# The split of wo moved to ScalarE and GpSimd, two quarters of x split a step later, and the first three ropes interleaved, in an attention and feed-forward layer

## The diff under test

ScalarE writes `woH` and GpSimd `woL` at the head of step 0 of section 0; VectorE did both in step 1, a quarter behind each of four units. `wo` is loaded into `Oc` in place of the tail of `Qs`, and the first load of attention output into `Oc` waits for the split. VectorE takes the high parts of x quarters 2 and 3 of the next batch at units 0 and 1 of step 4, no longer at units 9 and 10 of step 3. Of the three first tiles, the products of each are interleaved with the rest and low parts of the tile before; the second tile ropes in `xraw`, and ScalarE's queue issues the three DMAs that stack its middle and low parts.

```diff
--- before.py
+++ after.py
@@ -69,7 +69,7 @@
 PROJECT_AT = (3, 5, 7, 8)
 TURN = {1: 0, 3: 1}
 ROPES = {1: 3, 2: 4, 4: 5, 5: 6, 6: 7}
-SPLIT_X = {(2, 10): (0, 1), (3, 9): (2,), (3, 10): (3,)}
+SPLIT_X = {(2, 10): (0, 1), (4, 0): (2,), (4, 1): (3,)}
 FIRST = ((K_TILE, 0), (0, 1), (1, 2))
 N_ROPE = 5
 OUT_STEP = 4
@@ -165,6 +165,8 @@
         wq_in = [sem(f"wq_in{i}") for i in range(KT)]
         raw_in = sem("raw_in")
         wo_in = sem("wo_in")
+        wo_high = sem("wo_high")
+        wo_split = sem("wo_split")
         x0_in = [sem(f"x0_in{i}") for i in range(KT)]
         wq_high = sem("wq_high")
         xn_in = sem("xn_in")
@@ -312,13 +314,16 @@
             raw = Qs[:].rearrange("p h s -> p (h s)").bitcast(F32)
             Q0 = NH * S // 2 - KT * (NC + D)
             raw_q = raw[:, Q0:Q0 + KT * NC].rearrange("p (k n) -> p k n", k=KT)
-            raw_o = raw[:, Q0 + KT * NC:].rearrange("p (k n) -> p k n", k=KT)
+            raw_o = Oc
 
             def first_x(k):
                 return xraw[:, k] if k < 2 else rp[:, k - 2]
 
             def first_parts(n):
                 return masked if n == 1 else parts
+
+            def first_rope(n):
+                return xraw if n == 1 else rp
 
             def g_bank(parity):
                 return PS[:, BANK_G + parity, :]
@@ -340,7 +345,7 @@
                         sp.dma_start(raw_q[:, k], wqkv[:, k]).then_inc(wq_in[k], 16)
                     for dst, src in ((cs[:], cos), (sn[:], sin), (idb[:], ident), (mk, mask), (idf[:], identf)):
                         sp.dma_start(dst, src).then_inc(raw_in, 16)
-                    sp.dma_start(raw_o, wo).then_inc(wo_in, 16)
+                    sp.dma_start(raw_o[:], wo).then_inc(wo_in, 16)
 
                     def load(i, par):
                         for t in range(3):
@@ -439,6 +444,8 @@
                             if t:
                                 hold(sp, o_kept, t[0] * 32 + 48, passed)
                                 hold(sp, o_split, t[0] + 1, passed)
+                                if not sec.prev and t[1] == 0:
+                                    sp.wait_ge(wo_split, KT)
                                 sp.dma_start(Oc[:, t[1], :], o_dram[t[1], :, 0:HD, :]).then_inc(o_in[t[1]], 16)
                                 sp.dma_start(den[:], o_dram[t[1], :, HD, :].rearrange("h (c x) -> h c x", x=den.shape[1])
                                              ).then_inc(den_in, 16)
@@ -458,7 +465,9 @@
 
                     for tile, r in FIRST:
                         for part in range(3):
-                            stacks(tile, 0, r, part)
+
+                            if r != 1 or part == 0:
+                                stacks(tile, 0, r, part)
                     sections(Run(sp, section))
                     with sp.Fori(0, PAIRS - 1) as it:
                         for par in range(2):
@@ -523,6 +532,11 @@
                             r = ROPES.get(ps, 0) + b * N_ROPE
                             if sec.behind(st, 1):
                                 split_max(sec.behind(st, 1))
+                            if not sec.prev and st == 0:
+                                for k in range(KT):
+                                    pool.wait_ge(wo_high, k + 1)
+                                    pool.tensor_tensor(woL[:, k], raw_o[:, k], woH[:, k].bitcast(F32), ALU.subtract
+                                                       ).then_inc(wo_split, 1)
                             if sec.nxt and st in (3, 4):
                                 split_x(b + 1, 2 * st - 6)
                                 split_x(b + 1, 2 * st - 5)
@@ -619,13 +633,13 @@
                         sigmoid(0, 0)
                         sigmoid(1, 1)
 
-                    def high(r, to=parts):
+                    def high(r, to=parts, ro=rp):
                         act.wait_ge(added, r + 1)
-                        act.activation(to[:, 0], rp[:, 0], ACT.Copy).then_inc(hi_out, 1)
-
-                    def middle(r, to=parts):
+                        act.activation(to[:, 0], ro[:, 0], ACT.Copy).then_inc(hi_out, 1)
+
+                    def middle(r, to=parts, ro=rp):
                         act.wait_ge(rest, r + 1)
-                        act.activation(to[:, 1], rp[:, 1], ACT.Copy).then_inc(mid_out, 1)
+                        act.activation(to[:, 1], ro[:, 1], ACT.Copy).then_inc(mid_out, 1)
 
                     def exp_unit(g, n):
                         t, h, m = U2[n]
@@ -654,6 +668,10 @@
                             mine = ps in ROPES and sec.has(PROJECT[ps][1])
                             r = ROPES.get(ps, 0) + b * N_ROPE
                             g = sec.behind(st, LAG)
+                            if not sec.prev and st == 0:
+                                act.wait_ge(wo_in, 16)
+                                for k in range(KT):
+                                    act.activation(woH[:, k], raw_o[:, k], ACT.Copy).then_inc(wo_high, 1)
                             for n in range(NU):
                                 if g:
                                     exp_unit(g, n)
@@ -701,8 +719,15 @@
                     for n, (tile, r) in enumerate(FIRST):
                         if n == 2:
                             act.wait_ge(k_in[0], 96)
-                        high(r, first_parts(n))
-                        middle(r, first_parts(n))
+                        high(r, first_parts(n), first_rope(n))
+                        middle(r, first_parts(n), first_rope(n))
+                        if n == 1:
+                            for part, done in ((1, mid_out), (2, lo_out)):
+                                act.wait_ge(done, n + 1)
+                                for m in range(6):
+                                    if Q_PARTS[m] == part:
+                                        act.dma_start(Qs[HD * m:HD * (m + 1), 0:8, :], first_parts(n)[:, part, :]
+                                                      ).then_inc(q_in[0], 16)
                     sections(Run(act, section))
                     pair(0, True, False)
                     with act.Fori(1, PAIRS - 1) as it:
@@ -884,21 +909,53 @@
                             dve.tensor_scalar(mean[:], mv[:, :, 0], -1.0, None, ALU.mult)
                             dve.tensor_scalar(sd[:], mv[:, :, 1], EPS, None, ALU.add).then_inc(var_out, 1)
 
-                    def first_tile(r, n):
+                    def first_product(n, i):
+                        ps, ro, half = g_bank(n % 2), first_rope(n), P // 2
+                        if i == 0:
+                            dve.wait_ge(g_done, n + 1)
+                            if n == 2:
+                                dve.wait_ge(lo_out, 1)
+                            dve.tensor_tensor(ro[:, 0], ps, cs[:], ALU.mult)
+                        elif i == 1:
+                            dve.tensor_tensor(ro[0:half, 1], ps[half:P, :], sn[0:half, :], ALU.mult)
+                        else:
+                            dve.tensor_tensor(ro[half:P, 1], ps[0:half, :], sn[half:P, :], ALU.mult).then_inc(g_free, 1)
+
+                    def first_add(n):
+                        ro = first_rope(n)
+                        dve.wait_ge(g_free, n + 3)
+                        dve.tensor_tensor(ro[:, 0], ro[:, 0], ro[:, 1], ALU.add).then_inc(added, 1)
+
+                    def first_rest(n):
+                        ro, to = first_rope(n), first_parts(n)
+                        dve.wait_ge(hi_out, n + 1)
+                        dve.tensor_tensor(ro[:, 1], ro[:, 0], to[:, 0], ALU.subtract).then_inc(rest, 1)
+
+                    def first_low(n):
+                        ro, to = first_rope(n), first_parts(n)
+                        dve.wait_ge(mid_out, n + 1)
+                        dve.tensor_tensor(to[:, 2], ro[:, 1], to[:, 1], ALU.subtract).then_inc(lo_out, 1)
+
+                    def first_tiles():
                         for i in range(3):
-                            rope_products(r, (n, n % 2), i)
-                        dve.wait_ge(g_free, n + 3)
-                        dve.tensor_tensor(rp[:, 0], rp[:, 0], rp[:, 1], ALU.add).then_inc(added, 1)
-                        dve.wait_ge(hi_out, r + 1)
-                        to = first_parts(n)
-                        dve.tensor_tensor(rp[:, 1], rp[:, 0], to[:, 0], ALU.subtract).then_inc(rest, 1)
-                        dve.wait_ge(mid_out, r + 1)
-                        dve.tensor_tensor(to[:, 2], rp[:, 1], to[:, 1], ALU.subtract).then_inc(lo_out, 1)
+                            first_product(0, i)
+                        first_add(0)
+                        for n in range(len(FIRST)):
+                            nxt = n + 1 < len(FIRST)
+                            if nxt:
+                                first_product(n + 1, 0)
+                            first_rest(n)
+                            if nxt:
+                                first_product(n + 1, 1)
+                            first_low(n)
+                            if nxt:
```

(17 more changed lines are left out.)

## What the kernel has to compute

```python
def attn(x):
    q, k, v = heads(x @ Wq.T), heads(x @ Wk.T), heads(x @ Wv.T)
    q, k = apply_rope(q, cos, sin), apply_rope(k, cos, sin)
    k, v = repeat(k, 4), repeat(v, 4)
    logits = where(causal, q @ k.T / sqrt(16), min)
    out = softmax(logits) @ v
    return merge(out) @ Wo.T
def ffn(x):                       # W = mean_w + mean(|w - mean_w|) * sign(w - mean_w)
    return (silu(x @ W1.T) * (x @ W3.T)) @ W2.T
x = layernorm(x + attn(x))
x = layernorm(x + ffn(x))
```

## Where the time went without the edit

| | us |
|---|---|
| median of 3 runs | 978.47 |
| lowest, highest | 972.98, 980.70 |
| span of the profiled execution | 980.3 |
| its own time, highest of the three | 980.70 |
| TensorE busy | 897.7 (92%) |
| VectorE busy | 713.0 (73%) |
| ScalarE busy | 346.3 (35%) |
| GpSimd busy | 271.0 (28%) |

### Profiler output for the unedited kernel

The page is one execution under the profiler, slowest core; times in us unless marked ns, Lnnn a source line. Parts: engine busy times, 40 slices in busy tenths (PEclk is TensorE's granted clock), DMA queues, the critical chain, the costliest instruction groups (busy, mean ns, idle before and its releaser), DMA issues.

```text
span 980.3 us, 15521 instructions
## 1 busy us (share of the span) xinstructions
PE 897.7 (92%) x5186; PEld 609.7 (62%) x5186; DVE 713.0 (73%) x1875; ACT 346.3 (35%) x673; POOL 271.0 (28%) x334
## 2 busy tenths in 40 slices
PE   4489998799998999899899999999999999999993
PEld 3244444355444545444577888888888888888882
DVE  7677776656776767766559878777877787778776
ACT  3136665655665556654921111111111111111114
POOL 2136435744457442411432110011001100110011
PEclk9669999989997999999999999999999999999997
DMA  6937876745568623520340111011101110110004
GB/s 201 155 95 179 250 194 193 174 125 138 116 192 189 152 74 84 106 67 28 128 162 19 46 65 65 1 64 64 64 0 64 64 64 0 64 64 0 1 1 172
DMA packets 49691, 95.27 MB, mean 97 GB/s; under 512 B 11424, under 2 KB 25760, under 8 KB 48608
## 3 DMA queue, kind: packets, MB, share of 16 engines
q1 hardware_dynamic: 49632, 94.53, 34.9%
HBM read 66.72 MB, written 14.02 MB: 82 GB/s over the span
## 4 chain that ended last, share of the span: by engine, by line
PE 71%; DVE 14%; DMA 4%; issue 4%; SPq 2%; ACT 2%; POOL 1%; ACTq 0%; DVEq 0%; POOLq 0%
PE PS L1001 18%; PE PS L1002 18%; PE PS L1003 18%; PE PS L1100 6%; PE PS L1127 5%; DVE masked L853 5%; PE PS L1117 4%; PE PS L1119 2%; DMA Qs<-parts 2%; SPq L362 1%; DMA o_dram<-Oe 1%; DVE rp L845 1%; DMA xraw<-xt 1%; DVE bnst L879 1%; DVE y L874 1%
## 5 line engine op out<-in xcount | busy, mean ns | idle before, releaser
L853 DVE CUSTOM_DVE_ANT_0 masked<-PS,mkw 128x384 bf16<-128x384 f32 (+3 forms) x512 | 230.8, 486 | 114.5 <-PE PS L1100 111.8
L636 ACT ACTIVATE Pt<-PS 128x512 f32<-128x512 f32 (+1 forms) x352 | 191.4, 562 | 166.0 <-PE PS L1119 145.2
L1001 PE MATMUL PS<-XH,WH 128*128 128x512 f32 x448 | 174.5, 390 | 3.1 <-DVE XL L808 3.1
L1100 PE MATMUL PS<-Ks,Qs 96*128 96x384 bf16 (+3 forms) x512 | 136.2, 319 | 44.6 <-DVE negM L853 29.8
L1002 PE MATMUL PS<-XL,WH 128*128 128x512 f32 x448 | 174.3, 389 | 0.0
L1003 PE MATMUL PS<-XH,WL 128*128 128x512 f32 x448 | 174.3, 389 | 0.0
L588 ACT ACTIVATE sg<-PS 128x512 f32<-128x512 f32 x56 | 33.6, 599 | 369.4 <-PE PS L1003 369.4
L1117 PE MATMUL PS<-Qs,Ks 99*128 99x256 bf16 (+3 forms) x512 | 142.0, 311 | 1.9 <-DMA Qs<-mT 1.2
L752 DVE TENSOR_TENSOR y<-PS,y 128x512 f32<-128x512 f32 x224 | 139.4, 681 | 0.0
L482 POOL TENSOR_TENSOR Wr<-Wr 128x512 f32<-128x512 f32 x42 | 54.1, 1315 | 306.4 <-DMA Wr<-wall 306.4
L1100 PEld LDWEIGHTS PS<-Ks,Qs 96*128 96x128 bf16 x512 | 41.9, 100 | 147.2 <-DVE negM L853 100.0
(11 more groups left out here) (107 smaller groups left out, 1230.0 us busy)
## 6 DMA issues: line engine op xcount, KB each, us to landing
co<-wall SPq DMA_DIRECT2D x42, 512.0 KB, 5.4
Wr<-wall SPq DMA_DIRECT2D x42, 512.0 KB, 4.9
Qs<-parts SPq DMA_DIRECT2D x90, 128.0 KB, 3.9
o_dram<-Oe SPq DMA_DIRECT2D x32, 256.0 KB, 3.3
Oc<-o_dram SPq DMA_DIRECT2D x16, 256.0 KB
y<-x SPq DMA_DIRECT2D x4, 1024.0 KB, 8.4
Inv<-inv_dram SPq DMA_DIRECT2D x16, 256.0 KB
xraw<-xt SPq DMA_DIRECT2D x14, 256.0 KB, 4.4
```

The costliest lines, as they stand in the source:

```text
L636: act.activation(Pt[:, t % 2, h:h + m, P * t:S], PS[:, BANKS_P2[(g[0] * NU + n) % 3], 0:m * w].rearrange("p (m w) -> p m w", m=m), ACT.Exp ...
L853: least = dve.tensor_tensor_reduce(masked[:, (g[0] * NU + n) % 2, i * w:(i + 1) * w], bank, mkw[:, S - w:S], -1.0, -MASKED, ALU.add, ALU.m ...
L1001: pe.matmul(dst, stH, moH, start=(k == 0), stop=False)
L1100: last = pe.matmul(bank[:, i * w:(i + 1) * w], Qs[0:ROWS, GH * g[1] + h0 + i, P * t:P * (t + 1)], Ks[0:ROWS, g[1], 0:w], start=True, stop= ...
```

## A guess before measuring

The prediction took TensorE as the limit over most of the run, but VectorE in step 1 of section 0. Its terms, 4 + 2.5 + 1.5 = 8 us, carried to the end, gave 970.5 us, range 962 to 977.5.

## On the chip

Run time stayed within half a per cent, down by 0.42%.

| | before | after |
|---|---|---|
| median of 20 runs, us | 976.48 | 972.36 |
| lowest, highest | 972.82, 982.36 | 968.10, 975.75 |
| ratio after/before | | 0.9958, 95% interval 0.9942 to 0.9974 |
| span of the profiled execution | 980.3 | 973.5 |
| TensorE, VectorE busy | 897.7, 713.0 | 891.6, 708.5 |

The change makes the kernel faster by 0.42%, 4.1 us. The two profiled executions took 980.70 and 975.34 us by their own times, 4.2 and 3.0 us above their medians, so their spans, 6.8 us apart, are no measure of the gain.

What follows compares the result with a forecast made beforehand.

Steps and rivals of the forecast that it cites:

- The wo term: Step 1 of section 0: taking wo's split, 6.4 us, off VectorE leaves TensorE's own work as the limit; 4 us gained.
- The x term: Later cast of x quarters removes VectorE's DMA wait, 1.42 us in section 0 and 2.5 once more; 2.5 us gained.
- The ropes term: Before the first pass: interleaving starts the last stacking DMA about 1.5 us earlier; 1.5 us gained, though its landing may move less.
- The strongest way to the other side: Loads come no sooner and GpSimd's four subtractions delay weight differences, co loads and x loads: gains lost, 981 us.
- the one given 0.58: Whole kernel: the outcome that the time after the change lies within 1% of before, chance 0.58.

## Afterwards

### Why the forecast of the gain was twice too large

**What the change brought, and from where.** The kernel went from 976.48 to 972.36 us, 0.42% faster with an interval of 0.26% to 0.58%. The main cause is the split of the output weights taken off VectorE, which was the limit of step 1 of the first section: step 1 went from 13.40 us with VectorE busy for 12.98 to 9.08 us with 7.31. With this move and the interleaved ropes, and x split early as before, the kernel took 0.9973 of the time of before (0.9953 to 0.9993), 2.6 us less. The interleaving adds nothing, and the late split of x 0.4 to 2 us that the times don't tell from zero.

**The wo term (4 us forecast): right in mechanism, and in size as far as it was measured.** The forecast took 6.4 us off VectorE and kept 4, since TensorE's own work would then limit the step. The traces put it at 3.8 us: from the first pass (the first matmuls of attention) to VectorE's copy of the transposed row maxima in step 2 the mean is 29.2 us over three kernels with the split on VectorE and 25.4 over five without. In time it is 2.0 us with this part alone (interval from -0.7 to 4.9), and 3.4 and 4.9 us by the two other pairs of kernels that differ in it, each uncertain by some 3 us. What the forecast left out is that TensorE's own work gets shorter too: it was busy for 9.72 us of the step at a granted clock of 0.62, and for 8.02 at 0.81 after. That ScalarE and GpSimd had time for it was right too; they did it from 30 to 36 us, before and just as the first pass began.

**The x term (2.5 us forecast): probably somewhat high, 0.4 to 2 us measured.** The forecast read VectorE's wait for the DMA in two sections, 3.9 us, and allowed for some of it to be hidden. With the late split VectorE has no such wait left, step 3 to 4 of the second section is some 2 us shorter (15.3 to 16.4 us against 12.7 to 14.4), and that of the first and third 0.9 us each. The whole time moved by only 0.4 us with this part alone, by 1.8 when it was added to wo's part, and by 2.0 when it was left out of the change, and none is apart from zero. How much of the difference is hidden behind TensorE's queued work and how much is scatter stays open: these runs don't resolve 2 us.

**The ropes term (1.5 us forecast): wrong, 0 us.** This is the step that failed. Before the first pass twelve DMAs stack the parts of keys and first queries along the partitions. The forecast moved the last one's landing by as much as its issue. It noted that the DMA engines were busy for 0.85 of the time around it, but took the whole 1.5 us all the same, and the 0.85 was of the wrong stretch: the row that shows it is that of step 0, from 34.70 to 45.10 us, which begins when this DMA has landed. From 20 to 34 us the share before was 1.08, and from 22 us on the engines were busy all the time. The first pass starts 15.66 to 15.70 us after the first stacking DMA is issued in every kernel with the twelve full DMAs, interleaved or not, while the last of the twelve was issued 2 us earlier with the interleaving and then took 8.62 us in place of 6.74. Interleaving alone gave 1.0023 of the time of before (1.0003 to 1.0044), no gain. With seven of the eight key heads moved out of the way the distance fell to 12.99 us with interleaving and 14.48 without: the 1.5 us exist at the first pass, but only where the DMA engines have room, and even there they didn't reach the end (0.9974 of the time of before with the interleaving, 0.9961 without).

**The base.** The forecast started from 978.47 us, a median of three runs; that of twenty was 976.48. So 970.5 was 8 us below the one and 6 below the other. That it came within 1.9 us of the measured time is in part luck, since a base 2 us too high hid half of a gain forecast 4 us too large. Of these 4 us the ropes are 1.5; how the rest is shared between x and wo these runs don't resolve.

**The strongest way to the other side** was that GpSimd's four subtractions would delay its weight differences and all that hangs on them. That didn't happen in the changed kernel, because the subtractions end at 35.7 us and the weights land at 42 us. But the neighbourhood of the argument was right: in the kernel that stacked one key head first and so started step 0 some 2.7 us earlier, GpSimd's wait for these weights, 10.4 us long, held back the split of the maxima behind it, TensorE waited 4.2 us for that, and the time was 0.9974 of before, no better than the change without it (0.9953).

**The range and the chances** held: 972.36 lies in 962 to 977.5, and the outcome is the one given 0.58.

### What to carry to other kernels

Before an operation is moved ahead of a DMA, see whether the DMA engines are idle when it is issued, in a window that holds its flight and not the time after it: if their share is at its top from the first transfer to the last, what counts is what there is to move in front, and only the first issue, not the last, moves the landing. An experiment that is to relieve a resource must be checked to have done so: the halved transfers used half of the engines, and only their share in the trace told. And an engine that takes its work in order passes a late load on to the urgent work behind it, so a gain at the start has to be followed through the next wait.

### What the runs showed of the hardware that wasn't expected

- DMAs of 128 KB in rows of 1 KB from 128 partitions of SBUF onto 16 went at 122 to 124 GB/s with all 16 DMA engines busy, while the input loads from HBM, with rows of 2 and 3 KB onto 128 partitions, reached 416 GB/s in the same trace. Rows of 7 KB from DRAM onto 16 partitions went at 134 GB/s, and rows of 1 KB from 128 partitions to DRAM at 334 GB/s for the time that the engines were busy. So a busy engine isn't one that moves much, and the size of the rows isn't the reason here.
- DMAs onto 8 partitions moved 70 GB/s where those onto 16 moved 118, with the share of the engines at 0.56 and 1.15.
- VectorE's subtraction of 128x512 took 0.69 us, and 1.68 and 1.65 us in the two of the four quarters of wo, before, beside which GpSimd ran a subtraction of its own (from 47.64 and from 50.41 us). The Trainium skill, "GPSIMD Engine Reference", section 1. Specifications, says that GpSimd shares its SBUF interfaces with VectorE, and that they contend when a VectorE instruction has two SBUF inputs, as this one has; the trace agrees, though what GpSimd did at the time was not varied.
- The same step took 13.85 us at a granted clock of 1.00 and 17.87 at 0.81, in executions of kernels that differ little. The same kernel took 965.8 to 974.6 us in twelve executions, which is more than any part of this change is worth.
